# Feature sums of the context shared out over three layers, with rearranged heads and tails of the cross attentions

## What was changed

The 14 chunks of the feature sums are split: three go into L0_ffn, four into L1_attn, and seven stay in L2_xattn; a tensor that outlives the layers holds the sum so far. In the first two layers the matmuls stand between those of the layer. The loops of L2_xattn are unrolled, and its first two chunks' logits are put around the norm. The transposes of L0_ffn's weights go to L0_attn, in three groups. The factors of L3_xattn's turn are made in L2_xattn (`TurnFactors`, the same operations on theta and gate, loaded by a DMA of their own, with the factor of the scale multiplied in). In the cross attentions packed keys have three slots in place of two and are packed a step earlier, the last steps have another order, the dequantization begins at step 18 in place of 35, and the setup no longer waits for its loads; the constants are made in L0_xattn.

```diff
-XATTN_PACK = [("Wq", DC * D), ("Wk", DC * D), ("Wv", DC * D), ("Wo", DC * D), ("bq", DC), ("bk", DC),
+XATTN_PACK = [("Wq", DC * D), ("Wk", DC * D), ("bq", DC), ("bk", DC), ("Wv", DC * D), ("Wo", DC * D),
               ("bv", D), ("bo", D)]
+FIRST_PART = 2 * DC * D + 2 * DC
 PACKS = {
     "L0_xattn": XATTN_PACK,
     "L0_attn": [("W_q", DC * D), ("W_q_swapped", DC * D), ("W_dkv", DC * 64), ("W_uk", D), ("W_uk_swapped", D),
...
+    def load_first_weights(self, eng):
+        n, at, ins = columns(PACKS[LAYERS[0]])[1], weights_at(LAYERS[0]), self.ins[f"pack_{LAYERS[0]}"]
+        eng.dma_start(self.arena[:, at:at + FIRST_PART], ins[:, 0:FIRST_PART]).then_inc(self.loaded[0], 16)
+        eng.dma_start(self.arena[:, at + FIRST_PART:at + n], ins[:, FIRST_PART:n])\
+           .then_inc(self.second_part_loaded, 16)
...
+        if meanwhile:
+            meanwhile()
         self.output(pe, self.units - 1)
...
+    def tensor(self, pe, features):
         L = self.L
         self.scores(pe, 0)
         self.scores(pe, 1)
+        features.logits(pe, 1)
+        features.sums(pe, 0)
         for u in range(self.units):
             pe.wait_ge(L["p_divided"], u + 1)
-            if u >= 2:
-                pe.wait_ge(L["attended"], u - 1)
+            if u:
+                pe.wait_ge(L["attended"], u)
             for h in range(self.HEADS):
-                last = pe.transpose(L.ps[:, 4 + u % 2 * 2 + h // 4, h % 4 * S:(h % 4 + 1) * S],
+                last = pe.transpose(L.ps[:, 4 + h // 4, h % 4 * S:(h % 4 + 1) * S],
                                     self.p[:, u % 2, h, :], L.net.const("identity"))
             last.then_inc(L["pT_in_psum"], 1)
             if u + 2 < self.units:
                 self.scores(pe, u + 2)
             self.output(pe, u)
+            if u + 2 < features.count:
+                features.logits(pe, u + 2)
+            if u + 1 < features.count:
+                features.sums(pe, u + 1)
...
+            if u + 1 < features.count:
+                features.exponents(act, u + 1)
...
-DEQUANTIZED_FROM = 35
+DEQUANTIZED_FROM = 18
 E_BANKS, M_BANK, KV_BANK, ACC_BANK = (0, 1), 2, 6, 7
 TAIL_BANKS = E_BANKS + (KV_BANK,) + tuple(range(M_BANK, M_BANK + 4))
...
-        L, s = self.L, m % 2
+        L, s = self.L, m % 3
         if quarter == 0:
             sp.wait_ge(L["k_lo_ready"], m + 1)
-            sp.wait_ge(L["tails_filled"], 64)
-        if m >= 2:
-            sp.wait_ge(L["e_filled"], E_AT["scores", m - 2, 4 + quarter] + 1)
+            sp.wait_ge(L["tails_filled"], 80)
+        if m >= 3:
+            sp.wait_ge(L["e_filled"], E_AT["scores", m - 3, 4 + quarter] + 1)
         own = slice(32 * quarter, 32 * quarter + 32)
         sp.dma_start(self.k_packed[s][0:32, quarter, :, :].rearrange("p d t -> p (d t)").bitcast(F32),
                      self.k_ring[own, m % K_RING, 0, :, :].rearrange("p d t -> p (d t)").bitcast(F32))\
...
-            m, b = step - LAG + 1, block_turned(step)
+            m, b = step - LAG + 2, block_turned(step)
             if step + 3 < NCHUNK and step < LAG:
                 self.load_context(sp, step + 3)
             if step == 0:
...
-                self.pe_batch(pe, step, 0)
                 self.pe_unit(pe, m, 2)
+                if step == NCHUNK:
+                    self.pe_attend(pe, m - 1, 0)
                 if b is not None:
                     self.pe_turned(pe, b)
                 self.pe_unit(pe, m, 3)
-                if step == NCHUNK:
-                    self.pe_attend(pe, m - 1, 0)
+                self.pe_batch(pe, step, 0)
                 self.pe_attend(pe, m - 1, 1)
                 self.pe_unit(pe, m, 4)
                 self.pe_unit(pe, m, 5)
-                self.pe_batch(pe, step, 1)
                 if b:
                     self.pe_factor(pe, b)
                 self.pe_unit(pe, m, 6)
                 self.pe_unit(pe, m, 7)
                 self.pe_attend(pe, m, 0)
+                self.pe_batch(pe, step, 1)
+        if self.first:
+            pe.wait_ge(self.net.second_part_loaded, 16)
...
+    def wait_first(self, eng):
+        if self.first:
+            eng.wait_ge(self.net.first_loaded, 32)
+    def make_constants(self, dve):
+        L, net = self.L, self.net
+        if self.first:
+            identity = net.const("identity")
+            dve.tensor_copy(net.ident_bf[:, :], identity).then_inc(L["constants_made"], 1)
...
     def turn_queries(self, dve, o):
-        tn = self.turn
+        L, tn = self.L, self.net.turn
         for c in range(DC):
-            o.after(dve.tensor_scalar(self.qT_swapped[:, c, :], self.qT_swapped[:, c, :], tn[:, 20 + c:21 + c], None,
-                                      ALU.mult))
-            o.after(dve.scalar_tensor_tensor(self.qT[:, c, :], self.qT[:, c, :], tn[:, 22 + c:23 + c],
-                                             self.qT_swapped[:, c, :], ALU.mult, ALU.add))
+            dve.tensor_scalar(self.qT[:, c, :], L.ps[:, 0, c * S:(c + 1) * S], self.w("bq")[:, c:c + 1],
+                              tn[:, 22 + c:23 + c], ALU.add, ALU.mult)
+        for c in range(DC):
+            last = dve.tensor_scalar(self.qT_swapped[:, c, :], L.ps[:, M_BANK, c * S:(c + 1) * S],
+                                     self.w("bq_swapped")[:, c:c + 1], tn[:, 20 + c:21 + c], ALU.add, ALU.mult)
+        o.after(last)
+        o.after(dve.tensor_tensor(self.qT[:, :, :], self.qT[:, :, :], self.qT_swapped[:, :, :], ALU.add))
     def reduce_batch(self, dve, step, d):
...
-                early = min(step, NCHUNK) - DEQUANTIZED_FROM
-                late = max(step - NCHUNK, 0)
-                for i in range(2 if step < NCHUNK else 5):
-                    self.dequantize(dve, o, 2 * early + 5 * late + i)
+                for i in range(2):
+                    self.dequantize(dve, o, 2 * (step - DEQUANTIZED_FROM) + i)
...
+class TurnedWeights:
+    SHAPES = (("w_gate", 6), ("w_up", 6), ("w_down", 2))
+    def __init__(self, L):
+        self.L, self.net = L, L.net
+    def tensor(self, pe, n, banks):
+        name, row_blocks = self.SHAPES[n]
+        w = self.net.w(QUANTIZED, name, c=row_blocks)
+        for k in range(12):
+            r, c = k % row_blocks, k // row_blocks
+            last = pe.transpose(self.L.ps[:, banks[k // 4], k % 4 * P:(k % 4 + 1) * P], w[:, r, c * P:(c + 1) * P],
+                                self.net.const("identity"))
+        last.then_inc(self.L["w_in_psum"], 1)
+    def scalar(self, act, n, banks):
+        w = self.net.w(QUANTIZED, self.SHAPES[n][0])
+        act.wait_ge(self.L["w_in_psum"], n + 1)
+        for k in range(3):
+            last = act.activation(w[:, k * BANK:(k + 1) * BANK], self.L.ps[:, banks[k], :], ACT.Copy)
+        last.then_inc(self.L["w_turned"], 1)
...
+        self.turned.tensor(pe, 0, self.TURNED_IN[0])
         self.norm.tensor(pe)
...
+        self.turned.tensor(pe, 1, self.TURNED_IN[1])
         pe.wait_ge(L["qk_ready"], 2)
         pe.wait_ge(L["v_ready"], 1)
-        self.att.tensor(pe)
+        pe.wait_ge(L["w_turned"], 2)
+        self.att.tensor(pe, lambda: self.turned.tensor(pe, 2, self.TURNED_IN[2]))
...
+class FeatureSums:
+    M = 64
+    TILES = 7
+    CHUNKS = NT // TILES
+    SHARES = {"L0_ffn": (0, 3), "L1_attn": (3, 4), "L2_xattn": (7, 7)}
+    RING = 4
+    def __init__(self, L):
+        self.L, self.net = L, L.net
+        self.first, self.count = self.SHARES[L.name]
+        ring = min(self.RING, self.count)
+        self.ctxT = [L.sb(f"ctxT{c}", [P, DC, self.TILES * P]) for c in range(ring)]
+        self.ctx = [L.sb(f"ctx{c}", [P, self.TILES, D + 1]) for c in range(ring)]
+        self.rf = [L.sb(f"rf{c}", [P, self.TILES * self.M]) for c in range(2)]
+        if L.name == "L2_xattn":
+            self.projection = L.net.w(L.name, "projection", c=DC)
+        else:
+            self.projection = L.sb("projection", [P, DC, self.M])
+    def load_projection(self, sp):
+        sp.dma_start(self.projection[:, :, :].rearrange("p c m -> p (c m)"), self.net.ins["pack_L2_xattn"])\
+          .then_inc(self.L["projection_loaded"], 16)
+    def load(self, sp, i):
+        L, n, c = self.L, self.TILES, i % self.RING
+        m = self.first + i
+        ctxT = self.net.ins["ctxT"].rearrange("(c p) t -> p c t", p=P)
+        ctx = self.net.ins["ctx"].rearrange("(j p) d -> p j d", p=P)
+        if i >= self.RING:
+            sp.wait_ge(L["logits_in_psum"], i - self.RING + 1)
+        sp.dma_start(self.ctxT[c][:, :, :], ctxT[:, :, m * n * P:(m + 1) * n * P]).then_inc(L[f"ctxT_loaded{c}"], 16)
+        if i >= self.RING:
+            sp.wait_ge(L["chunk_summed"], i - self.RING + 1)
+        sp.dma_start(self.ctx[c][:, :, 0:D], ctx[:, m * n:(m + 1) * n, :]).then_inc(L[f"ctx_loaded{c}"], 16)
+    def gpsimd(self, pool):
+        for c in self.ctx:
+            last = pool.memset(c[:, :, D:D + 1], 1.0)
+        last.then_inc(self.L["feature_ones_ready"], 1)
+    def start(self, pe):
```

(144 more changed lines are left out.)

273 lines of the change are left out of this document (113 added, 160 removed).

## What the kernel has to compute

```python
rf_q = jnp.exp(jnp.einsum('bld,md->blm', Q * inv_sqrt_d, projection)) / math.sqrt(m)
rf_k = jnp.exp(jnp.einsum('bld,md->blm', K * inv_sqrt_d, projection))
KV = jnp.einsum('blm,bld->bmd', rf_k, V)      # K = V = context, m = 64, d = 256
Z = jnp.sum(rf_k, axis=1)
out = jnp.einsum('blm,bmd->bld', rf_q, KV)
normalizer = jnp.einsum('blm,bm->bl', rf_q, Z) + EPS
return out / normalizer[..., None]
...
x = x + _L0_xattn_ref(_layernorm(x, axis=-1), ctx_1024, ...)
x = x + _L0_attn_ref(_layernorm(x, axis=-1), ...)
x = x + _L0_ffn_ref(_layernorm(x, axis=-1), ...)     # 4-bit weights, activations quantized five times
x = x + _L1_xattn_ref(...)
x = x + _L1_attn_ref(...)                            # 32 heads of 32
x = x + _L1_ffn_ref(...)                             # 8 experts
x = x + _L2_xattn_ref(...)
...
x = x + _L3_xattn_ref(...)                           # queries turned by theta, mixed by a gate
```

## Baseline

| what | before |
|---|---|
| PE busy | 1596.9 us (89%) |
| DVE busy | 1028.9 us (57%) |
| ACT busy | 935.6 us (52%) |
| first 6.4 us of the span (setup) | DVE 1.50 us busy, PE none |
| 440 to 456.2 us (end of L0_xattn) | PE 9.00 us busy, DVE 8.04 us |
| 456.2 to 494 us (L0_attn) | PE 24.04 us busy, DVE 17.17 us, granted clock 0.68 |
| L1739, 36 transposes of weights in L0_ffn | PE 6.2 us |
| DMA over the span | 234.89 MB, mean 130 GB/s |

### Its profile

The page is one execution under the profiler, slowest core; times in us unless marked ns, Lnnn a source line. Parts: engine busy times, 40 slices in busy tenths (PEclk is TensorE's granted clock), DMA queues, the critical chain, the costliest instruction groups (busy, mean ns, idle before and its releaser), DMA issues. The chain is left out here.

```text
span 1801.4 us, 48551 instructions
## 1 busy us (share of the span) xinstructions
PE 1596.9 (89%) x19953; PEld 1386.4 (77%) x19959; DVE 1028.9 (57%) x1429; ACT 935.6 (52%) x1834; POOL 694.5 (39%) x618
## 2 busy tenths in 40 slices
PE   6999999998648999999999659898489999999965
PEld 5888888886537888888887549776368888888852
DVE  6666667776448777667773330001586666665622
ACT  4677767676123655555556213100157676767642
POOL 5655555540006555555540000000065555555202
PEclk9999999999668999999999869899599999999986
DMA  5665655543015665665554109484156555555440
GB/s 156 159 146 140 149 145 128 131 109 86 1 37 146 177 156 145 161 153 140 141 133 104 34 13 363 172 287 151 56 127 166 126 134 131 128 132 126 105 118 3
DMA packets 153853, 234.89 MB, mean 130 GB/s; under 512 B 24968, under 2 KB 71428, under 8 KB 152580
## 3 DMA queue, kind: packets, MB, share of 16 engines
q1 hardware_dynamic: 145698, 224.57, 47.2%
q10 hardware_dynamic: 7938, 7.23, 1.6%
HBM read 107.32 MB, written 0.23 MB: 60 GB/s over the span
## 5 line engine op out<-in xcount | busy, mean ns | idle before, releaser
L1278 DVE TENSOR_REDUCE L_xattn_maxima<-L_xattn_ps 128x4 f32<-128x1024 f32 x588 | 691.7, 1219 | 353.0 <-PE L_xattn_ps L841 351.1
L1018 ACT ACTIVATE L_xattn_p_ring<-L_xattn_ps 128x512 f32<-128x512 f32 x1176 | 676.5, 600 | 352.1 <-PE L_xattn_ps L890 350.6
L890 PE MATMUL L_xattn_ps<-L_xattn_q_packed,L_xattn_k_packed 128*128 128x256 f32 x2352 | 472.7, 304 | 8.5 <-DMA L_xattn_k_packed<-L_xattn_k_ring 6.0
L890 PEld LDWEIGHTS L_xattn_ps<-L_xattn_q_packed,L_xattn_k_packed 128*128 128x128 f32 x2352 | 344.4, 190 | 67.5 <-issue 29.3
L926 PE MATMUL L_xattn_ps<-L_xattn_p_ring,L_xattn_v_ring 128*17 128x128 f32 x9408 | 291.8, 275 | 1.0 <-ACT L_xattn_p_ring L1018 1.0
L809 PE MATMUL L_xattn_ps<-L_xattn_ctx_halves,L_xattn_w_halves 128*128 128x256 f32 x1764 | 262.7, 287 | 0.7 <-POOL L_xattn_ctx_halves L1165 0.6
L926 PEld LDWEIGHTS L_xattn_ps<-L_xattn_p_ring,L_xattn_v_ring 128*17 128x17 f32 x9408 | 244.5, 98 | 24.3 <-ACT L_xattn_p_ring L1018 1.6
L813 PE MATMUL L_xattn_ps<-L_xattn_w_halves,L_xattn_ctx_halves 128*128 128x256 f32 x1764 | 259.3, 285 | 0.3 <-ACT L_xattn_k_full L1031 0.3
L1180 POOL TENSOR_TENSOR L_xattn_k_ring<-L_xattn_k_full,consts 128x512 fp32r<-128x512 f32 x147 | 154.8, 1053 | 260.3 <-ACT L_xattn_k_full L1031 145.2
L809 PEld LDWEIGHTS L_xattn_ps<-L_xattn_ctx_halves,L_xattn_w_halves 128*128 128x128 f32 x1764 | 235.0, 194 | 4.0 <-issue 2.0
L813 PEld LDWEIGHTS L_xattn_ps<-L_xattn_w_halves,L_xattn_ctx_halves 128*128 128x128 f32 x1764 | 231.8, 192 | 2.9 <-ACT L_xattn_k_full L1031 0.7
(11 more groups left out here) (348 smaller groups left out, 1178.6 us busy)
## 6 DMA issues: line engine op xcount, KB each, us to landing
L_xattn_k_packed<-L_xattn_k_ring SPq DMA_DIRECT2D x588, 128.0 KB, 2.4
L_xattn_ctx_chunk<-in_ctx_chunks SPq DMA_DIRECT2D x147, 256.0 KB, 3.4
L_xattn_k_packed<-L_xattn_k_ring SPq DMA_DIRECT2D x588, 64.0 KB, 2.1
L_ffn_W<-in_experts_W SPq DMA_DIRECT2D x16, 1024.0 KB, 12.6
L_xattn_ctxT<-in_ctxT SPq DMA_DIRECT2D x14, 896.0 KB, 7.2
L_xattn_ctx<-in_ctx SPq DMA_DIRECT2D x14, 896.0 KB, 5.3
L_xattn_mask_chunk<-L_xattn_mask ACTq DMA_DIRECT2D x49, 128.0 KB, 3.1
weights<-in_pack_L_attn SPq DMA_DIRECT2D x46, 128.0 KB, 3.5
```

Source lines behind the costliest of these rows:

```text
L890: last = pe.matmul(L.ps[:, bank, d * 2 * S:(d + 1) * 2 * S], self.k_packed[s][:, quarter, d, half * P:(half + 1) * P], q[:, 2 * pair:2 * p ...
L1018: act.activation(self.p[t % P_RING][:, 4 * quarter:4 * quarter + 4, :], L.ps[:, E_BANK[unit], :].rearrange("p (h n) -> p h n", n=S), ACT.Exp)\
L1278: dve.tensor_reduce(out[:, 4 * v:4 * v + 4], L.ps[:, M_BANK + 2 * v:M_BANK + 2 * v + 2, :] .rearrange("p b (k n) -> p (b k) n", k=2), AX_X ...
```

## Forecast, written ahead of the run

TensorE was taken to bound the feature layer (busy 99.39 of 105.20 us). Gains of 49.7 + 7 + 3 + 4 + 3 less 11, 6 - 2 and 2 made 49.7 us, so 1751 us, range 1738 to 1766 us.

## On the chip

The kernel now needs 2.6% less time.

The changed kernel took 1754.7 us (median of 4 runs, 1754.37 to 1756.13) against 1801.16 us (4 runs, 1799.62 to 1804.48): a ratio of 0.9738 with a 95% interval from 0.9720 to 0.9755. The profiled execution took 1754.79 us, with a span of 1753.0 us.

| layer | before, us | after, us | difference |
|---|---|---|---|
| setup | 6.4 | 4.6 | -1.8 |
| L0_xattn | 450.1 | 444.0 | -6.1 |
| L0_attn (takes the transposes) | 38.1 | 38.9 | +0.8 |
| L0_ffn (three chunks) | 44.9 | 54.7 | +9.8 |
| L1_xattn | 465.3 | 461.9 | -3.3 |

The account below looks back on a forecast made before the run.

Parts of the forecast that it names:

- The seven chunks were to take 49.7 us off L2_xattn: L2_xattn, bounded by TensorE: seven of 14 chunks leave, 7.1 us each, so the layer loses 49.7 us.
- The 7.1 us a chunk: L2_xattn: price of one chunk, from 52.2 + 47.1 us of logits and sums for 14 chunks.
- L1_attn was to grow by 11 us: L1_attn, TensorE idle 26.2 of 68.60 us: four chunks bring 28.4 us of matmuls, partly absorbed, 11 us of growth.
- L0_ffn was to grow by 6 us less 2 us for the transposes: L0_ffn, TensorE idle 21.7 of 43.00 us: three chunks bring 21.3 us; growth 6 us, less 2 us for leaving transposes.
- L0_attn was to grow by 2 us for the transposes: L0_attn: takes the transposes from L0_ffn in its gaps, for 2 us.
- The ready turn factors were to bring 7 us in L3_xattn: Head of L3_xattn: queries done at 1307.2 us, masked queries start at 1316.1 us; ready factors save some 7 us.
- The ends were to bring 4 + 3 us: Ends of cross attentions: L0_xattn, half idle on TensorE with VectorE dequantizing, loses 4 us; other two tails 1.5 us each.
- The setup was to bring 3 us: Setup before the first layer: its 6.4 us shrink by 3 us.
- The worst case: Whole kernel: chunks exposed for 72 us at low clock, L1_attn units serialized 8 us more, heads giving only 5 us; 1826 us.

## Review

### Why the prediction was right, and which of its terms were not

The total was right: 1751 us forecast, 1754.7 us measured. The main cause is that seven of the 14 chunks of feature sums left a layer that TensorE bounds and cost little where they went: with all 14 back in L2_xattn and the rest of the change kept, the kernel took 1796.28 us beside 1804.06 us for the kernel before (ratio 0.9964), while the full change had 0.9743 and 0.9738 in two comparisons. About 40 us of the 46.5 us are the sharing's (35 to 46 us by the ends of the intervals). That the total came so close is in part luck, as wrong terms cancelled: in the traces L1_attn was 15.8 us better than forecast, and the rest of the kernel together 17.1 us worse. The terms one by one:

- **The seven chunks were to take 49.7 us off L2_xattn; they took 43.3 us.** The 7.1 us a chunk was the mean over all 14. It held the start at the low clock, 17.0 us for the first two chunks' logits and one sum, which stays (19.1 us after, with a wait of 1.33 us for the second load). A chunk at the full clock takes 6.46 us, so seven are 45.2 us.
- **L1_attn was to grow by 11 us, since its head and tail can't be filled and one pair of banks serves all units; it shrank by 4.8 us.** The step that failed was to price the layer's own matmuls as fixed and to expose a part of the added ones. With stand-in matmuls in the same places, which load nothing and yield nothing, the layer took 68.2 us at a clock of 0.95; with nothing in those places, in the same new form (one pair of banks, another order), 67.9 us at 0.78. The 26 us of matmuls were free: the layer's own fell from 37.7 to 30.1 us busy. The kernel before took 72.9 us at 0.69, with TensorE idle for 17.2 us ahead of the transposes; its last projection took 6.6 us and its scores 11.6 us, after the change 3.7 and 7.7 us. Of the 4.8 us by which the layer shrank, none is shown to come from the chunks, as the new form without them was as short; whether that form or chance raised its clock is open. The changed kernel itself took 68.1 us at 0.95 in one trace and 71.0 us at 0.91 in another. That agrees with the Trainium skill, "TensorE: Matmul & The Clock Gate", section "What's actually happening": the number of matmuls that run at the low clock at a kernel's start differs between runs of one kernel. (The forecast also had each unit wait on VectorE for five passes of 1.2 us; the trace has four, and an exponent of 1.06 us on ScalarE.)
- **L0_ffn was to grow by 6 us less 2 us for the transposes; it grew by 9.8 us.** Without chunks it took 45.1 and 44.9 us in two traces (44.9 us before), so the transposes' leaving was worth nothing and the three chunks cost 9.6 us (8.0 us in a second trace of the changed kernel, which took 53.1 us). The step that failed was the price of the first chunk, which was to stand before the projections while its load was still landing. Its logits run at the low clock for 6.21 us, and the quantized rows wait for them from 492.69 to 499.0 us. The projections behind them still start at the low clock, and the first sums delay the third maximum by 3.2 us. These two waits, 6.3 + 3.2 us, are nearly all of the 9.6 us. Three chunks saved 3 x 6.46 = 19.4 us in L2_xattn, so they still pay by 10 us.
- **L0_attn was to grow by 2 us for the transposes;** it grew by 0.8 us, which is less than it varies: six other traces with the transposes there have 35.3 to 38.8 us, the one before 38.1 us.
- **The ready turn factors were to bring 7 us in L3_xattn; the layer gained 2.8 us, and its end alone 3.3 us.** The masked queries did start 6.5 us earlier in the layer, and 2.7 us were left at the sixth chunk; the next six lost 3.0 us. The step that failed was to count a gain in the head as a gain of the layer. Two losses are seen. One is in the head: by the first turn of the maxima 3.8 of the 6.5 us were gone. 2.0 us went in the masked queries and the pass behind them (two VectorE operations of 3.21 us together and one of 1.51 us, before 2.36 and 0.41 us), 0.8 us in the first reductions and their waits, and 1.0 us in three short VectorE operations (see the last section). The other is in the queue: the packing of keys, moved a step forward, stands ahead of the first load of the shift (the turned row maxima) in SyncE's queue, which was issued at 1292.92 us, 3.2 us after TensorE turned the maxima (1289.76 us). With the packing a step later it was issued 0.6 us after the turn, as before the change, the same six chunks took 48.3 us instead of 51.3 us, and the kernel 1750.37 us instead of 1757.71 us on the same chip. What kept the head's VectorE operations longer was not tried.
- **The ends were to bring 4 + 3 us; they brought 9.3 + 4.9 + 3.3 = 17.5 us.** That was under-sized, and L0_xattn and L1_xattn as wholes gained 6.1 and 3.3 us, since their chunks 6 to 12 lost 3.5 and 1.1 us. The waits for packed keys, 6.0 us over the kernel, are gone, and in L0_xattn the dequantization left the last steps: put back there alone, that end took 48.1 us instead of 43.3 to 44.2 us. The new order of the last steps was not tried alone.
- **The setup was to bring 3 us;** the time to the first norm fell by 1.8 us, to the landing of the constants.
- **An unchanged layer, L3_ffn, took 2.6 us more,** at a clock of 0.59 instead of 0.67. In the traces of the other variants of the changed kernel it took 37.4 us once and 39.4 to 40.3 us otherwise; why was not pursued.
- **The worst case was put at 1826 us,** with the seven chunks finding no gaps and running at the low clock for 72 us. Its terms add up to 1816 us (1801 - 49.7 + 72 + 8 less 5, 3, 4 and 3). It did not come: the seven chunks' places cost 9.6 us in L0_ffn and nothing that can be measured in L1_attn.

One attempt at the lost time went wrong: with the shift's load issued ahead of the packing in each step, the kernel took 1788.27 us (0.9907 of the kernel before). SyncE's queue waited 97.9 us instead of 28.7 us in L0_xattn for shifts that were not ready. The wait alone does not explain it, for with the packing a step later the queue waited 78.5 us there and the kernel was the fastest of all. What differs is what stands behind the wait: eight packing loads and then the next context, issued 5.9 us after the shift in one case and 0.7 us after it in the other. That this order makes the 30 us is argued from the traces, not tried by itself.

### What to carry to other kernels

Work that depends on nothing of the layer should leave a stage that its engine bounds and go to stages where the same engine waits on others; price it there by gaps, and the stage's own matmuls at both levels of the clock. Put it behind what the next step of the chain needs: by the trace the chunk ahead of L0_ffn's projections cost most, 6.3 of 9.6 us. When transfers are moved forward in a queue that issues in order, look at which later, more urgent one they now stand ahead of, what each one waits for, and what then stands behind that wait.

### What the runs showed of the hardware

- With TensorE's gaps filled, L1_attn's transposes fell from a mean of 428 to 279 ns each (406 ns in the new form with the gaps empty), and 26.1 us of added matmuls left the layer no longer (68.1 us; 67.9 us without them). Stand-ins on weights did the same (279 ns, 68.2 us), so neither the loads nor the exponents matter.
- One program varies by when the clock rises: L1_attn of the changed kernel took 68.1 us at 0.95 and 71.0 us at 0.91, and the kernel with all chunks in L2_xattn took 1788.8 us at a mean clock of 0.931 and 1800.35 us at 0.923, the ends of five runs.
- Short VectorE operations can take as long as a GpSimd operation beside them lasts. In the timeline of the changed kernel:

```profile
1287.27 1.04 POOL L1182 TENSOR_TENSOR L_xattn_ctx_halves<-L_xattn_ctx_chunk,consts 128x512 fp32r<-128x512 f32 x1
1287.33 1.01 DVE L1279 TENSOR_SCALAR L_xattn_stage<-L_xattn_maxima 128x16 fp32r<-128x16 f32 x1
...
1288.37 0.18 DVE L1280 SCALAR_TENSOR_TENSOR L_xattn_stage<-L_xattn_maxima,L_xattn_stage 128x16 fp32r<-128x16 f32 x1
1288.38 1.29 POOL L1185 TENSOR_TENSOR L_xattn_ctx_halves<-L_xattn_ctx_chunk,L_xattn_ctx_halves 128x512 fp32r<-128x512 f32 x1
1288.58 1.12 DVE L1281 TENSOR_TENSOR L_xattn_shift<-L_xattn_stage 128x16 f32<-128x16 f32 x1
...
1289.76 0.30 PE L905 MATMUL L_xattn_ps<-consts,L_xattn_stage 128*64 128x128 f32 x1 [1.45 <-DVE L_xattn_shift L1281]
```

And the same three operations in the kernel before:

```profile
1339.31 0.20 DVE L1291 TENSOR_SCALAR L_xattn_stage<-L_xattn_maxima 128x16 fp32r<-128x16 f32 x1
1339.44 1.04 POOL L1162 TENSOR_TENSOR L_xattn_ctx_halves<-L_xattn_ctx_chunk,consts 128x512 fp32r<-128x512 f32 x1
1339.55 0.97 DVE L1292 SCALAR_TENSOR_TENSOR L_xattn_stage<-L_xattn_maxima,L_xattn_stage 128x16 fp32r<-128x16 f32 x1
...
1340.55 0.17 DVE L1293 TENSOR_TENSOR L_xattn_shift<-L_xattn_stage 128x16 f32<-128x16 f32 x1
```

Before the change one of the three is long, after it two, and from the first one's start to the last one's end they take 2.37 us instead of 1.41 us; TensorE waits for the last. Each long one ends 0.03 us after a GpSimd operation that had begun before it. In the changed kernel's whole trace ten of the 117 operations of these three lines took over 0.3 us, and all ten ended so; the 99 that no GpSimd operation overlapped took 0.18 us at most. The Trainium skill, "SBUF — State Buffer", section "Who interferes with whom", says that VectorE and GpSimd have one pair of ports in common, which one instruction holds for its whole length while the other blocks. By it a VectorE instruction with two SBUF inputs, as at L1281, contends with a GpSimd instruction that reads SBUF, and one in a 2-port mode contends with GpSimd too. The rows agree in time; which mode L1279 ran in they do not show, and no run here took the GpSimd operation away, so the cause is argued, not shown.
